# Experts' answers added onto the output in memory block by block; normalised columns kept for the mixing part; constants waited for in two groups

## The chip, the cores and the metric

The kernel runs on one core of a Trainium2 chip (trn2). A core has TensorE (PE; PEld is its weight load), VectorE (DVE), ScalarE (ACT), GpSimd (POOL) and SyncE (SP), which run side by side and wait for each other on semaphores, and 16 DMA engines that move data between the on-chip memory and the device memory. The metric is the time of one execution in device microseconds; the median of several runs counts.

## The reference

Two decoder layers on `x`, 16 sequences of 128 tokens by 256, with a context of the same shape. Six parts, each on a layer-normalised `x` and added to it: sliding-window attention with 32 heads, cross attention, a router over 64 expert biases, an attention with a memory, a mixing part over all sequences, and a mixture of 8 experts of which each token takes two:

```python
x = x + _L0_attn_ref(_layernorm(x), ...)
x = x + _L0_xattn_ref(_layernorm(x), ctx_2048, ...)
x = x + _L0_ffn_ref(_layernorm(x), ...)
x = x + _L1_attn_ref(_layernorm(x), ...)
x = x + _L1_xattn_ref(_layernorm(x), ctx_2048, ctx_2048, ...)
x = x + _L1_ffn_ref(_layernorm(x), ...)
```

The mixing part forms one 128 by 128 matrix for each of two heads, from a sum over all 16 sequences, so no sequence can go through it before all have passed the four parts ahead of it:

```python
masked = scores * Dn[None, :, :, :]
A = jnp.maximum(jnp.abs(masked.sum(axis=0)), 1.0)
O = jnp.einsum('hst,bthe->bshe', A, V).reshape(b, s, dim)
Y = (O - mu) / jnp.sqrt(var + GN_EPS) * gn_gamma + gn_beta
return jax.nn.relu(x @ wg_w) * Y @ wo_w
```

The experts: the two largest of eight logits choose, a softmax over these two gives the weights, and each expert is `(silu(gate) * up) @ down`.

## The kernel before, in words

The program has three stages after the start.

**Start.** SP issues all loads: the first inputs, the weights of the first attention (semaphore `w_in`), then 30 loads of constants on one semaphore, `consts`. TensorE and VectorE wait until all 30 have landed (lines 879, 1335). SP then clears a scratch area in device memory of 19200 rows of 256 numbers, ten DMAs of 1920 KB (line 847).

**Attention part.** Eight turns, a loop, of two sequences each (index `u`). The order of the work on every engine is a table written out by hand (`TENSOR_TURN`, `VECTOR_TURN` and so on), in which the two sequences are interleaved; entries with a `+` belong to the next turn. `all_turns` runs the entries. At the end of its four parts a sequence is normalised for the mixing part, transposed by TensorE (`tr4`) and its columns are copied to `xT[u]` by `xTn(u, 4)`. They feed the sum over sequences, and the buffer is overwritten by `xTn(u, 1)` in the next turn. The sequence itself stays on the chip in `xall`.

**Mixing part.** Four turns of four sequences (`tensor_b`, `scalar_b`, `vector_b`, `pool_b`, `sync_b`). VectorE takes statistics of `xall` (b0), POOL makes the inverse roots, VectorE normalises (b0n), TensorE transposes (line 382), ScalarE copies the columns out (line 491), TensorE multiplies (b1). Then follow the group norm (b2, b2n), a second transpose and product, the addition to `xall` with new statistics (b4), the normalisation into `sent` (b4n), a third transpose and the logits (b3, copied by b6). Choosing the two experts of a turn's tokens (`chosen_of`) and finding their places (`slots_of`) is done in the turn behind it; POOL then scatters each sequence's normalised rows to their two places in the scratch, eight indirect DMAs a turn (`send`, line 744). Beside it SP loads two experts' weights a turn, which ScalarE (`w_high`, lines 495 and 496) and VectorE (`w_low`, lines 639 and 641) split into high and low halves of 16 bits. VectorE's low half waits for ScalarE's, and the next load of a buffer waits for the low half.

**Expert part.** The scratch holds each expert's tokens in blocks of 128 rows, 39 blocks at most. For each block SP loads the rows (line 793), TensorE transposes them and multiplies by the expert's weights, ScalarE copies the answer out (`answer`, line 531), and SP writes it back over the block's rows (line 797). When all 39 are written, POOL gathers each sequence's two answers, 32 indirect DMAs (line 767), VectorE adds them to `xall` with their weights (line 727), and SP stores the output in four pieces (line 808).

The weights of the two answers are made once, after the last turn, on VectorE and ScalarE (lines 690 to 694 and 507). A step `apart` is a semaphore increment on an engine that keeps two of its operations in order.

## Time and profile before

| | |
|---|---|
| median of 3 runs | 1888.0 us (1886.93 to 1888.16) |
| the profiled execution | 1885.38 us, of which the span from first to last instruction is 1883.6 |
| granted clock of TensorE, mean over the span | 0.781 of full speed |
| busy: PE, PEld | 1360.4 us (72%), 1031.4 us (55%) |
| busy: DVE, ACT, POOL | 1290.3 us (69%), 654.8 us (35%), 208.7 us (11%) |
| device memory | 36.40 MB read, 31.06 MB written |
| start, until TensorE's first instruction | 38.4 us |

The shares are averages over stages with different limits. A stage is read with the view of busy times in a window, and then with the timeline, which lists the instructions of all engines in order of time and, in brackets, how long an engine stood idle ahead of one and who released it. For a DMA the view by line gives the time from the start of its issue to its landing.

### The profile page before, as it was taken

Reading aid. Unit: us, or ns where it says so; the run is one execution under the profiler, and the core shown is the slowest. Engines: PE = TensorE matmul, PEld = TensorE weight load, DVE = VectorE, ACT = ScalarE, POOL = GpSimd, SP = SyncE. Lnnn points to the kernel's source line nnn. Section 1 sums busy time; section 2 is a strip of 40 time slices with the busy share of each in tenths; the row PEclk is TensorE's granted clock in tenths of the full one; section 3 lists DMA queues with packets and bytes.
Section 4 is the critical chain, followed back from the end, with each engine's and each line's share of the span. In section 5 each row is a group of like instructions: output and inputs, shape, how many; then the busy total and the mean of one; then the engine's idle time right before and its main releaser. Section 6 shows DMA issues by size and latency. Waiting matters only on the chain.

```text
span 1883.6 us, 37522 instructions
## 1 busy us (share of the span) xinstructions
PE 1360.4 (72%) x14598; PEld 1031.4 (55%) x14598; DVE 1290.3 (69%) x2573; ACT 654.8 (35%) x1530; POOL 208.7 (11%) x401
## 2 busy tenths in 40 slices
PE   1786777687678767786877687778776556399980
PEld 0674566566555645574656456556655345266650
DVE  3877697779677877877787769677876566533332
ACT  2234423433342345233423433343344223133330
POOL 1000001000000000000001000100000255500006
PEclk9896788688859875886689788868876666699995
DMA  9900000000000000000000000000000322111114
GB/s 349 311 2 1 8 8 1 1 13 2 1 1 14 2 1 1 13 2 1 2 13 2 1 13 3 1 1 2 2 1 1 119 105 90 45 60 57 61 46 132
DMA packets 47741, 70.10 MB, mean 37 GB/s; under 512 B 4736, under 2 KB 42048, under 8 KB 46016
## 3 DMA queue, kind: packets, MB, share of 16 engines
q1 hardware_dynamic: 44480, 59.08, 9.3%
q0 software_dynamic: 3072, 8.39, 1.3%
q8 instruction: 131, 2.15, 0.5%
q14 instruction: 58, 0.48, 0.1%
HBM read 36.40 MB, written 31.06 MB: 36 GB/s over the span
## 4 chain that ended last, share of the span: by engine, by line
issue 65%; PE 16%; DVE 8%; POOL 6%; ACT 2%; SPq 1%; DMA 0%; POOLq 0%; DVEq 0%; ACTq 0%
PE ps L863 12%; POOL rstd L1298 3%; POOL experts L767 2%; SPq L818 1%; POOL rstd L1297 1%; PE ps L867 1%; DVE experts L639 1%; PE ps L455 1%; PE ps L382 1%; PE ps L965 1%; ACT big L1216 1%; DVE ptf L1465 1%; PE ps L428 1%; ACT experts L495 0%; DVE ptf L597 0%
## 5 line engine op out<-in xcount | busy, mean ns | idle before, releaser
L1216 ACT ACTIVATE big<-ps,st 128x128 f32<-128x128 f32 x768 | 205.5, 407 | 206.4 <-DVE st L1543 206.4
L965 PE MATMUL ps<-ident,big 128*128 128x128 f32 x1024 | 185.5, 349 | 33.9 <-ACT big L1216 18.3
L1465 DVE TENSOR_TENSOR ptf<-ps,ptf 128x1024 f16<-128x1024 f32 x128 | 154.6, 1221 | 67.2 <-ACT ptf L1222 65.9
L965 PEld LDWEIGHTS ps<-ident,big 128*128 128x128 f32 x1024 | 164.5, 186 | 60.7 <-ACT big L1216 31.6
L1222 ACT ACTIVATE ptf<-ps 128x1024 f16<-128x1024 f32 x128 | 130.6, 1030 | 91.7 <-PE ps L965 91.7
L1297 POOL TENSOR_TENSOR rstd<-mv,eps 128x1 f32<-128x1 f32 x80 | 18.3, 229 | 1278.2 <-DVE mv L1356 1278.2
L1541 DVE TENSOR_REDUCE st<-ps 128x8 f32<-128x1024 f32 x96 | 116.9, 1218 | 35.5 <-PE ps L863 35.5
L863 PE MATMUL ps<-wo,qhl 128*128 128x256 f32 x512 | 119.3, 388 | 15.1 <-DVE qhl L1470 12.6
L863 PEld LDWEIGHTS ps<-wo,qhl 128*128 128x128 f32 x512 | 96.0, 192 | 32.3 <-issue 13.2
L863 PE MATMUL ps<-experts,ptf 128*128 x468 | 108.7, 382 | 0.0
L867 PE MATMUL ps<-xT_h,wq_h 128*128 128x128 f16 x512 | 90.8, 222 | 0.0
L1202 ACT ACTIVATE qhl<-big 128x1024 f16<-128x1024 f32 x32 | 33.8, 1057 | 163.6 <-DVE big L1430 161.2
L867 PE MATMUL ps<-xT_l,wq_h 128*128 128x128 f16 x512 | 90.2, 220 | 0.0
L867 PE MATMUL ps<-xT_h,wq_l 128*128 128x128 f16 x512 | 90.2, 220 | 0.0
L706 DVE TENSOR_TENSOR vall<-vall,ps 128x512 f32<-128x512 f32 x39 | 26.8, 688 | 91.4 <-ACT vall L519 91.4
L867 PE MATMUL ps<-k_h,qhl 32*128 32x64 f16 x2048 | 70.5, 212 | 19.6 <-DVE qhl L1434 12.4
L867 PEld LDWEIGHTS ps<-k_h,qhl 32*128 32x128 f16 x2048 | 65.8, 106 | 27.8 <-DVE qhl L1434 19.0
L888 PE MATMUL ps<-ident,xn 128*128 128x128 f32 x128 | 36.4, 378 | 59.8 <-DVE xn L1361 59.8
L863 PEld LDWEIGHTS ps<-experts,ptf 128*128 128x128 f16 x468 | 46.2, 99 | 47.5 <-issue 1.7
L863 PE MATMUL ps<-vp3h,ptf 128*128 128x9 f16 x1024 | 48.2, 169 | 32.2 <-DVE ptf L1465 32.1
L863 PEld LDWEIGHTS ps<-vp3h,ptf 128*128 128x128 f16 x1024 | 42.8, 100 | 50.7 <-DVE ptf L1465 50.7
L867 PE MATMUL ps<-k_l,qhl 32*128 32x64 f16 x1024 | 69.2, 212 | 0.0
(316 smaller groups left out, 3443.6 us busy)
## 6 DMA issues: line engine op xcount, KB each, us to landing
scratch<-mixT SPq DMA_DIRECT2D x10, 1920.0 KB, 16.7
big<-in_gu SPq DMA_DIRECT2D x8, 1024.0 KB, 5.1
ptf<-scratch SPq DMA_DIRECT2D x39, 128.0 KB, 2.0
scratch<-ptf SPq DMA_DIRECT2D x39, 128.0 KB, 1.7
kf<-in_dn SPq DMA_DIRECT2D x8, 512.0 KB, 6.0
xin<-in_x SPq DMA_DIRECT2D x16, 128.0 KB, 2.1
cin<-in_ctx SPq DMA_DIRECT2D x16, 128.0 KB, 2.6
big<-in_wq SPq DMA_DIRECT2D x2, 1024.0 KB, 6.3
```

Of the source, the lines that this page charges most:

```text
L767: pool.indirect_dma_start(back[b][k], None, scratch, bass.IndirectOffsetOnAxis(ap=slots[:, k, b:b + 1], axis=0))\
L863: return pe.matmul(o, l, r, start=start, stop=stop)
L867: return pe.matmul(o, l, r, start=start, stop=False, skip_group_check=True)
L888: m = pe.transpose(ps_f(u, bank, P, k * P), src[u][:, k * P:(k + 1) * P], ident[:])
L965: m = pe.transpose(ps_f(u, j // 4, P, (j % 4) * P), big[u][:, j * P:(j + 1) * P], ident[:])
L1202: f(d, b, ACT.Copy).then_inc(sig(f"q0h{h}", u), 1)
L1216: m = f(big[u][:, c], ps_all[u][:, c], ACT.Exp, scale=scale, bias=st32[u][:, 3, j:j + 1])
L1222: f(pt_h[u][:, c], ps_all[u][:, c], ACT.Copy).then_inc(sig(f"pt{n}h{h}", u), 1)
L1297: link(pool.tensor_tensor(y, var, eps[:, e:e + 1], ALU.add))
L1298: pool.tensor_tensor(y, y, minus_half, ALU.pow).then_inc(sig(done, u), 1)
L1465: S(u, tt(pt_l[u][:, c], ps_all[u][:, c], pt_h[u][:, c], ALU.subtract), f"pt{n}l{h}")
L1541: link(red(m_, p8, AX.X, ALU.max))
```

## The change

**Answers.** The output in device memory gets one more sequence's worth of rows, which takes the answers of the scratch rows that no token fills and is cut off on return. In every mixing turn SP stores the turn's four sequences of `xall` to the output after they have got the mixing part's result. A scratch row has four more numbers: the weight of the answer and the token's row in the output travel with the row. So there are two copies of each sent row (`parcel`), one with each weight: VectorE writes one as before, ScalarE copies the other (`b_twin`), and the weights are made turn by turn (`gate_exp`, `weights_of`). `answer` multiplies by the weight in its copy out of PSUM, and POOL adds the block's rows onto the output with an indirect DMA that adds (`compute_op=ALU.add`), each after the one before has landed (`landed`). The gathers, VectorE's additions, the writing back and the stores at the end are gone. A block's rows are now overwritten by the rows of six blocks later only after its accumulation has landed.

**Columns.** In the attention part SP stores each sequence's `xT[u]` to device memory (`normed`) after `xTn(u, 4)`; `xTn(u, 1)` of the next turn waits for that store. In the mixing part SP loads these columns for a turn ahead, and b0, b0n, their inverse roots, the transposes and the copies out are gone. The third transpose's columns go to `aT_b`, so that `xT_b` is free earlier, and b1 of a turn waits until the logits of the turn before are copied (`b_logits`).

**Constants.** Seven loads stay on `consts`; 25 are on `later`, which TensorE, VectorE and SP wait for: TensorE and VectorE ahead of the first stage that is not in `FIRST`, SP ahead of the clearing.

```diff
+RW, WEIGHT, PLACE = DM + 4, DM, DM + 1
...
         if ahead:
+            if later and name not in FIRST:
+                later()
+                later = None
             stages[name](u)
+    if later:
+        later()
...
-        n_consts = 16 + 2 + 9 + 3
+        n_consts, n_later = 4 + 1 + 1 + 1, 14 + 2 + 8 + 1
...
                 def b1(u):
-                    W("b_xT", u)
+                    pe.wait_ge(sig("b_normed", u), 16 * (it + 1))
+                    if it > 0:
+                        pe.wait_ge(sig("b_logits", u), it)
...
-                each(lambda u: tr(u, "b_tr", "b_ln", 1, xn_b))
                 each(b1, 0, 1)
...
-                for u in range(4):
-                    out_of_psum(u, "b_tr", xT_b, "b_xT")
+                if it > 0:
+                    gate_exp(it - 1)
                 w_high(0)
...
+                for u in range(4):
+                    f(parcel[1][u][:, 0:DM], sent[u], ACT.Copy).then_inc(sig("b_twin"), 1)
...
                 if j >= 3:
-                    act.wait_ge(sig(f"row_out{j % 3}"), 16 * (j // 3))
-                f(row_out[j % 3], ps_y(), ACT.Copy).then_inc(sig("c_yo"), 1)
+                    act.wait_ge(sig("landed"), 16 * (j - 2))
+                f(row_out[j % 3], ps_y(), ACT.Copy, scale=row_in[j % 6][:, WEIGHT:WEIGHT + 1]).then_inc(sig("c_yo"), 1)
...
+            def weights_of(it):
+                dve.wait_ge(sig("gate_exp"), it + 1)
+                e, total = [gate_w[:, n, 4 * it:4 * it + 4] for n in (0, 2)]
+                first = sent_w[0][:, :, WEIGHT]
+                link(ts(total, e, 1.0, None, ALU.add))
+                link(dve.reciprocal(first, total))
+                mark(tt(sent_w[1][:, :, WEIGHT], first[:, 0:2], e[:, 0:2], ALU.mult))
+                for u in (2, 3):
+                    mark(tt(parcel[1][u][:, WEIGHT:WEIGHT + 1], first[:, u:u + 1], e[:, u:u + 1], ALU.mult))
+
             def slots_of(it):
+                weights_of(it)
                 dve.wait_ge(sig("b_ranks"), it + 1)
...
-                each(b0)
-                each(b0n)
                 if it > 0:
                     chosen_of(it - 1)
...
                 each(b4n)
+                places()
                 each(b6)
...
-            for g in range(4):
-                dve.wait_ge(sig(f"back{g}"), 128)
-                for k in range(2):
-                    for b in range(4 * g, 4 * g + 4):
-                        last = stt(xall[:, b, :], back[b][k], gate_w[:, 1 + k, b:b + 1], xall[:, b, :], ALU.mult, ALU.add)
...
-            for b in range(NSEQ):
-                for k in range(2):
-                    pool.indirect_dma_start(back[b][k], None, scratch,
-                                            bass.IndirectOffsetOnAxis(ap=slots[:, k, b:b + 1], axis=0))\
-                        .then_inc(sig(f"back{b // 4}"), 16)
+            pool.wait_ge(sig("stored"), 16 * (BTURNS + 1))
+            for j in range(NB):
+                pool.wait_ge(sig("c_yo"), j + 1)
+                if j >= 1:
+                    pool.wait_ge(sig("landed"), 16 * j)
+                place = row_in[j % 6][:, PLACE:PLACE + 1].bitcast(I32)
+                pool.indirect_dma_start(out_rows, bass.IndirectOffsetOnAxis(ap=place, axis=0), row_out[j % 3], None,
+                                        compute_op=ALU.add).then_inc(sig("landed"), 16)
...
+            def columns(it):
+                for u in range(4):
+                    if it > 0:
+                        sp.wait_ge(sig("b_mix", u), at("b_mix", it - 1, u))
+                    sp.dma_start(xT_b[u], kept[4 * it + u]).then_inc(sig("b_normed", u), 16)
...
+            columns(0)
             for it in range(BTURNS):
                 for p in range(2):
                     if it > 0:
                         sp.wait_ge(sig(f"w{p}_lo"), it)
                     load(p, 2 * it + p)
+                if it + 1 < BTURNS:
+                    columns(it + 1)
+                for u in range(4):
+                    sp.wait_ge(sig("b_var5", u), at("b_var5", it, u))
+                sp.dma_start(outs[:, 4 * it:4 * it + 4, :], xall[:, 4 * it:4 * it + 4, :]).then_inc(sig("stored"), 16)
...
                 if j >= 6:
-                    sp.wait_ge(sig("c_xT"), j - 5)
+                    sp.wait_ge(sig("landed"), 16 * (j - 5))
...
-            sp.wait_ge(sig("zeros"), 9)
+            sp.wait_ge(sig("later"), 16 * n_later)
...
+            def keep(u, it, place):
+                sp.wait_ge(sig("xT4", u), at("xT4", it, u))
+                sp.dma_start(normed[place, u].rearrange("o p d -> (o p) d"), xT[u][:].rearrange("p k t -> p (k t)"))\
+                    .then_inc(sig("kept", u), 16)
...
             def xTn(u, n):
                 W(f"tr{n}", u)
+                if n == 1:
+                    dve.wait_ge(sig("kept", u), turn[u] * 16 + 1)
+                    apart(dve)
```

How the instructions stand. On TensorE, from a mixing turn's logits (`gw`, the weights of the gate) to the next turn's products of the mixing matrix (`vall`, the values) before:

```order
L863 MATMUL ps1<-gw,ptf1 128x8 [waits s_b_columns3]
L863 MATMUL ps1<-gw,ptf1 128x8
L382 MATMUL ps0<-ident,xn0 128x128 [waits s_b_rows0]
L382 MATMUL ps0<-ident,xn0 128x128
L382 MATMUL ps0<-ident,xn1 128x128 [waits s_b_rows1]
L382 MATMUL ps0<-ident,xn1 128x128
L382 MATMUL ps1<-ident,ptf0 128x128 [waits s_b_rows2]
L382 MATMUL ps1<-ident,ptf0 128x128
L382 MATMUL ps1<-ident,ptf1 128x128 [waits s_b_rows3]
L382 MATMUL ps1<-ident,ptf1 128x128
L863 MATMUL ps0<-vall,mixT 128x128 [waits s_mixT,s_b_columns0]
L863 MATMUL ps0<-vall,mixT 128x128
```

and the same place with the change (`blank` is the tile that now holds the mixing matrix):

```order
L900 MATMUL ps1<-gw,ptf1 128x8 [waits s_b_columns3]
L900 MATMUL ps1<-gw,ptf1 128x8
L900 MATMUL ps0<-vall,blank 128x128 [waits s_mixT,s_b_logits0,s_b_normed0]
L900 MATMUL ps0<-vall,blank 128x128
L900 MATMUL ps0<-wgo,xT0 128x256 x2
```

The eight transposes between are gone; the products stand directly behind the logits and wait for the copied logits and the loaded columns. On SP, the end of a mixing turn and the loads of the next turn's expert weights before:

```order
L774 DMA big0<-in_gu 128x2048 [waits s_w0_lo]
L775 DMA kf0<-in_dn 128x1024
L774 DMA big1<-in_gu 128x2048 [waits s_w1_lo]
L775 DMA kf1<-in_dn 128x1024
L774 DMA big0<-in_gu 128x2048 [waits s_w0_lo]
```

and with the change:

```order
L807 DMA xT0<-normed 128x256 [waits s_b_product0]
L807 DMA xT1<-normed 128x256 [waits s_b_product1]
L807 DMA ptf0<-normed 128x256 [waits s_b_product2]
L807 DMA ptf1<-normed 128x256 [waits s_b_product3]
L820 DMA out_0<-xall 128x4x256 [waits s_b_var2,s_b_var3,s_b_var1,s_b_var0]
L794 DMA big0<-in_gu 128x2048 [waits s_w0_lo]
L795 DMA kf0<-in_dn 128x1024
L794 DMA big1<-in_gu 128x2048 [waits s_w1_lo]
L795 DMA kf1<-in_dn 128x1024
```

The weights' loads, which waited for the low half alone, now also stand behind the output's store and its wait for the turn's last statistics. On POOL, behind the last scatters, before:

```order
L744 DMA scratch<-cT1,slots 19200x256 x2
L744 DMA scratch<-ptf0,slots 19200x256 x2
L744 DMA scratch<-ptf1,slots 19200x256 x2
L767 DMA experts<-scratch,slots 128x256 [waits s_row_out2,s_row_out1,s_row_out0]
L767 DMA experts<-scratch,slots 128x256 x31
L139 UNCONDITIONAL_BRANCH
```

and with the change:

```order
L765 DMA scratch<-ptf0,slots 19200x260
L765 DMA scratch<-rows,slots 19200x260
L765 DMA scratch<-ptf1,slots 19200x260
L788 DMA out_0<-ptf1,ptf0 2176x256 [waits s_c_yo,s_stored]
L788 DMA out_0<-ptf1,ptf0 2176x256 [waits s_landed,s_c_yo] x38
L149 UNCONDITIONAL_BRANCH
```

The 32 gathers, which waited once for all answers, have become 39 accumulations, each of which waits for its own answer and for the landing of the one before.

## Rows read from the trace of the kernel before

**Rows 1.** The page: its first line, and GB/s moved in 40 slices of the span.
```profile
span 1883.6 us, 37522 instructions
...
GB/s 349 311 2 1 8 8 1 1 13 2 1 1 14 2 1 1 13 2 1 2 13 2 1 13 3 1 1 2 2 1 1 119 105 90 45 60 57 61 46 132
```

**Rows 2.** Stages: length, busy us (instructions) of each engine, PEclk, DMA share, GB/s.
```profile
1474.00:1648.00 174.00, 89.97 (x372) 72.83 (x372) 112.84 (x321) 40.72 (x65) 84.37 (x128) 0.66 0.26 97
...
1648.00:1832.00 184.00, 180.15 (x1170) 118.79 (x1170) 66.71 (x117) 69.57 (x157) 0.00 (x0) 0.98 0.18 56
```

**Rows 3.** Timeline, ACT, expert part: start us, us, engine, line, operation, count [idle before].
```profile
1663.60 0.38 ACT L531 ACTIVATE ptf<-ps 128x256 f32<-128x256 f32 x1 [0.66 <-PE ps L863]
...
1668.15 0.39 ACT L531 ACTIVATE ptf<-ps 128x256 f32<-128x256 f32 x1 [0.66 <-PE ps L863]
...
1827.36 0.39 ACT L531 ACTIVATE ptf<-ps 128x256 f32<-128x256 f32 x1 [0.66 <-PE ps L863]
...
1831.65 0.38 ACT L531 ACTIVATE ptf<-ps 128x256 f32<-128x256 f32 x1 [1.76 <-PE ps L863]
```

**Rows 4.** Line 767, the gathers: POOL ns min/median/max, first and last start; landing.
```profile
L767 POOL DMA_INDIRECT experts<-scratch,slots x32: 942/946/1148, 1834.6 to 1874.1; - x32
...
DMA to landing us min/median/max: 2.7/2.8/3.9
```

**Rows 5.** Timeline at the last scatters, and landing of all scatters (line 744).
```profile
1634.43 0.17 DVE L587 CAST slots<-slot_f 128x8 int32<-128x8 f32 x1
...
1634.89 1.04 POOL L744 DMA_INDIRECT scratch<-cT,slots  x1 [9.60 <-DVE slots L587]
...
DMA to landing us min/median/max: 2.4/2.4/6.0
```

**Rows 6.** Timeline, DVE, end of mixing turn 0 and head of turn 1.
```profile
1507.52 0.18 DVE L599 BATCH_NORM_AGGREGATE ptf<-ptf 128x2 f32<-128x6 f32 x1
...
1513.28 0.17 DVE L633 COPY lg<-ps 128x8 f32<-128x8 f32 x1 [0.69 <-PE ps L863]
...
1517.94 0.18 DVE L565 TENSOR_REDUCE tops<-lg 128x4 f32<-128x32 f32 x1
...
1521.42 0.43 DVE L597 BATCH_NORM_STATS2 bst<-ps 128x6 f32<-128x256 f32 x1 [0.43 <-PE ps L863]
...
1522.73 0.43 DVE L597 BATCH_NORM_STATS2 bst<-ps 128x6 f32<-128x256 f32 x1 [0.55 <-PE ps L863]
...
1525.06 2.26 DVE L639 TENSOR_TENSOR experts<-big,experts 128x2048 f16<-128x2048 f32 x1
```

**Rows 7.** Timeline, DVE: the weights of the two answers, after the last turn.
```profile
1638.95 0.17 DVE L690 TENSOR_TENSOR gate_w<-tops 128x16 f32<-128x16 f32 x1
...
1640.02 0.21 DVE L694 TENSOR_TENSOR gate_w<-gate_w 128x16 f32<-128x16 f32 x1
```

**Rows 8.** Timeline, mixing turn 0: an issue, high half, low half of expert weights.
```profile
1474.65 0.42 SPq L775 DMA_DIRECT2D kf<-in_dn  x1
...
1482.07 1.04 ACT L496 ACTIVATE experts<-kf 128x1024 f16<-128x1024 f32 x1
...
1486.39 2.26 DVE L639 TENSOR_TENSOR experts<-big,experts 128x2048 f16<-128x2048 f32 x1
```

**Rows 9.** DMA issues by line: KB each, median us to landing.
```profile
kf<-in_dn SPq DMA_DIRECT2D x8, 512.0 KB, 6.0
...
out<-xall SPq DMA_DIRECT2D x4, 512.0 KB, 3.3
```

**Rows 10.** Timeline, start: wait for constants, clearing, second turn's input read.
```profile
33.71 0.07 DVE L1336 MEMSET sm<- 128x16 f32 x1 [1.17 <-DMA memw<-in_memw]
...
29.59 49.34 SPq L847 DMA_DIRECT2D scratch<-mixT  x10
...
203.13 0.43 DVE L1354 BATCH_NORM_STATS2 bst<-xin 128x6 f32<-128x256 f32 x1
```

**Rows 11.** Line 1354, statistics: who waited for it (us in all, times).
```profile
  DVE mv L1356: 1.7, 11
```

More of the change, by code:

```diff
@@ L66 @@
     "var": [f"var{n}" for n in range(5)], "ln": [f"ln{n}" for n in range(5)],
-    "xT": [f"xT{n}" for n in range(1, 5)], "b_var": [f"b_var{n}" for n in ("", "g", "5")],
+    "xT": [f"xT{n}" for n in range(1, 5)], "b_var": [f"b_var{n}" for n in "g5"],
     "rotated": ["k0r", "q0r0", "q0r1"], "split": ["xT0", "v0", "kv0_out", "q0_out0", "q0_out1"],
@@ L115, with all_turns @@
 """
-def all_turns(eng, own, order, stages, turn):
+FIRST = {"l0", "n0", "a0v", "k0", "v0", "k0l", "q1", "q2", "q3", "q4", "ql0", "ql1", "a0", "a1a", "a1b", "a1c", "a20",
+         "a21", "a22", "a23", "a3m", "a30", "a31", "a32", "a33", "T00", "T01", "a50", "a51", "a52", "a53"}
+def all_turns(eng, own, order, stages, turn, later=None):
     order = [(int(item[0]), item[1] == "+", item[2:]) for item in order.split()]
@@ L203, in program @@
         tri, route = sb("tri", [P, 2 * P], H16), sb("route", [P, 16 + NB + NE * NE])
-        scratch = nc.dram_tensor("scratch", (SLOTS, DM), F32, kind="Internal").ap()
+        normed = nc.dram_tensor("normed", (TURNS, 2, P, DM), F32, kind="Internal").ap()
+        scratch = nc.dram_tensor("scratch", (SLOTS, RW), F32, kind="Internal").ap()
         with ExitStack() as first_part:
@@ L316, in program @@
         PER = {"act": 0, "pool": 14, "pool_b": 12, "dve": 144, "dve_b": 44, "dve_c": 26}
-        sent = [x[:].rearrange("p k t -> p (k t)") for x in cT] + [x[:, 1792:2048] for x in ptf]
+        rows_f = rows[:].rearrange("p i d -> p (i d)")
+        sent_w = [rows_f[:, 0:4 * RW].rearrange("p (u c) -> p u c", c=RW),
+                  rows_f[:, 4 * RW:6 * RW].rearrange("p (u c) -> p u c", c=RW)]
+        parcel = [[rows_f[:, u * RW:(u + 1) * RW] for u in range(4)],
+                [rows_f[:, u * RW:(u + 1) * RW] for u in (4, 5)] + [x[:, 1560:1560 + RW] for x in ptf]]
+        sent = [x[:, 0:DM] for x in parcel[0]]
         stage_gu = [b[:] for b in big]
@@ L342, in program @@
         hTl = [v32[:, 2560 + n * 256:2560 + (n + 1) * 256].bitcast(H16) for n in range(2)]
-        e32 = experts[:].rearrange("p e n -> p (e n)")
-        back = [[e32[:, (2 * b + k) * 512:(2 * b + k + 1) * 512].bitcast(F32) for k in range(2)] for b in range(NSEQ)]
+        out_rows = out.rearrange("b t d -> (b t) d")
         def ps_b(u, bank, w=512, o=0):
@@ L487, in scalar_b, with gate_exp @@
         def scalar_b(act, f):
+            def gate_exp(it):
+                gap = gate_w[:, 0, 4 * it:4 * it + 4]
+                act.wait_ge(sig("gate_gap"), it + 1)
+                f(gap, gap, ACT.Exp).then_inc(sig("gate_exp"), 1)
             for it in range(BTURNS):
@@ L754, in pool_b @@
                 for u in range(4):
-                    rs(u, "", 0)
-                for u in range(4):
                     rs(u, "g", 2)
@@ L779, in sync_b @@
                 sp.wait_ge(sig("mixqkv_out", u), at("mixqkv_out", TURNS - 1, u))
+            kept = normed.rearrange("i u p d -> (i u) p d")
+            def columns(it):
[3 more added lines that the diff above has]
+                    sp.dma_start(xT_b[u], kept[4 * it + u]).then_inc(sig("b_normed", u), 16)
+            for u in range(2):
+                sp.wait_ge(sig("kept", u), 16 * TURNS + 1)
+            columns(0)
             for it in range(BTURNS):
@@ L856, in _ @@
                     sp.dma_start(cin[u][:], cs[nx, u].rearrange("o p d -> (o p) d")).then_inc(sig(f"x_in{u}"), 16)
+                for u in range(2):
+                    keep(u, it, bass.ds(it, 1))
+            for u in range(2):
+                keep(u, TURNS - 1, slice(TURNS - 1, TURNS))
             sync_b(sp)
@@ L1155, in _, with later @@
                 "tr4": lambda u: transposes_x(u, "tr4", 1, xn, "ln4"), "mx1": a31, "mx2": a32}
-            all_turns(pe, Own(pe, "pe_own", 0), TENSOR_TURN, stages, turn)
+            def later():
+                pe.wait_ge(sig("later"), 16 * n_later)
+            all_turns(pe, Own(pe, "pe_own", 0), TENSOR_TURN, stages, turn, later)
             tensor_b(pe, mm, mm3)
@@ L1320, in _ @@
             stt = dve.scalar_tensor_tensor
+            for u in range(2):
+                dve.sem_inc(sig("kept", u), 1)
             mark(dve.memset(acc[:], 0.0))
@@ L1671, in _ @@
                 "n4": lambda u: norm(u, 4, xr[u][:]), "xT4": lambda u: xTn(u, 4), "a32v": a32}
-            all_turns(dve, own, VECTOR_TURN, stages, turn)
+            all_turns(dve, own, VECTOR_TURN, stages, turn, later)
             vector_b(dve, own)
```

114 lines of the change are left out of this document (53 added, 61 removed).

## Prediction, made before the change was run

> **What bounds the kernel now.** I read the page's first lines, then the stages, then the timeline where each stage begins and ends. The span is 1883.6 us [rows 1]. The two late stages have different limits [rows 2]. In the mixing part, 1474 to 1648, TensorE is busy for 90 of 174 us and VectorE for 113: there the engines wait for each other in a chain, and what shortens the chain shortens the stage. In the expert part TensorE is busy for 180 of 184 us at a granted clock of 0.98, so nearly always at the level of 2.4 GHz: only less TensorE work would shorten it, and anything that comes round faster than one block is free. One block comes round every 4.55 us, from the first answer's copy at 1663.60 to the second's at 1668.15 [rows 3]. After the last copy (1831.65 + 0.38 = 1832.03) 51.6 us remain to the end of the span. They are 32 gathers, one after the other on POOL from 1834.6 to 1874.1, some 1.25 us apart, each landing 2.8 us after its issue began [rows 4], and the adds and stores behind them. Nothing of TensorE's runs there.
>
> **Part 1, the tail.** Removed: the 32 gathers, the 32 adds, the four stores at the end and the 39 stores of answers. In their place 39 indirect DMAs add a block's answers onto the output in memory, each issued when its copy is done and when the DMA before it has landed. So the price is one accumulation's full period, issue to landing to next issue, set against the 4.55 us of a block. No row shows an accumulating DMA. The nearest is the scatter of the mixing part: the same instruction on the same queue, 128 rows of 1 KB to memory, landing 2.4 us after its start; it starts 0.3 us after its releaser (cast of the slots done at 1634.43 + 0.17, send at 1634.89) [rows 5]. Lower bound: the add costs nothing, 0.3 + 2.4 = 2.7 us. Upper bound: a whole gather has to land before a whole scatter, 0.3 + 2.8 + 2.4 = 5.5 us. I take the scatter plus half a gather, 0.3 + 2.4 + 1.4 = 4.1 us, nearer to the scatter, because the gather's descriptor writing on POOL (0.95 us [rows 4]) and its completion are in the scatter's 2.4 already, and what is added is a read within the same transfer.
>
> The rows show a latency, hardly a transfer: 128 KB in 2.4 us is 55 GB/s, while the page's first slice moved 349 GB/s [rows 1]. The Trainium skill (Collectives: The Full Stack, section "Why ReduceScatter is half of AllGather") says that an add in the DMA path costs no cycles of its own but needs two source reads, so that the read side carries twice the bytes. Taken as a rate, at the slice's 349 GB/s, that would add under 0.4 us, a period near 3.1, and the sum below would come out 3 us lower; taken as a second latency it is my upper bound.
>
> At 4.1 us the accumulations fit under the 4.55 of a block; TensorE's work is the cover, and it leaves 0.45. At the end the copies come faster, so the last three accumulations line up: the third from last copy ends at 1827.36 + 0.39 = 1827.75 [rows 3], three periods give 1840.05, and the final wait some 0.3: 1840.4, which is 43.2 us before the old end. Behind the new wait on POOL stands only the next accumulation. On SP the load of a block's rows now waits until the accumulation six blocks earlier has landed; that is two blocks of slack, so nothing. The weight by which the answer's copy now multiplies costs nothing in a copy of 0.38 us.
>
> **Part 2, the mixing turns.** Removed from each of four turns: statistics, inverse roots, normalisation, eight transposes and four copies. Added: four loads of kept columns by SP, a turn ahead; the gap and five small operations for the weights; four copies of places; four copies of rows on ScalarE; one store. In turns 1 to 3 VectorE ends its last logits copy at 1513.28 + 0.17 = 1513.45 and begins to choose experts only at 1517.94; the 4.5 us between are what goes [rows 6]. On the way to the weights' low half, which began at 1525.06, VectorE also waited 0.43 and 0.55 us for TensorE's products [rows 6]; these now start before the choosing, and that idling goes too, 1.0 us. The gap and the weights cost at most what they did at the old place, from 1638.95 to 1640.02 + 0.21, 1.3 us [rows 7]. Net 4.5 + 1.0 - 1.3 = 4.2 us a turn, 12.6 for three. The copies of places lie in VectorE's wait for the logits, ScalarE's in its idle time.
>
> The cover here is thin. The expert weights of turns 1 to 3 are now loaded only after the output's store, which waits for the last statistics, done at 1507.52 + 0.18 [rows 6]: two issues of 0.42 [rows 8], then 6.0 us for the later of the two loads [rows 9], so at about 1514.5, or 1517.8 if the store's 3.3 us lie ahead of it. ScalarE can use them once the choosing (3.05 us, 1517.94 to 1521.42 - 0.43), the gap and the exponential (some 0.5) are through, at 1517.0. So at worst they are 0.8 late. The two high halves take some 3 us (1.04 for 1024 elements [rows 8], about twice that for 2048) and would have ended at 1520.0, 0.9 before the low half's new place at 1520.9: just enough.
>
> Turn 0 gains less. SP issues four column loads, 0.42 us each, before the weights; ScalarE's high halves then end near 1485.2 instead of 1482.07 + 1.04, with some of the columns' 0.5 MB ahead of them, and the low half starts there instead of at 1486.39 [rows 8]: 1.2 us. In the last turn the weights stand ahead of the slots instead of behind the block table: 1.3 us more. Sum of part 2: 12.6 + 1.2 - 1.3 = 12.5 us.
>
> **Part 3, the start.** VectorE idled 1.17 us for the last constant [rows 10]; that leaves the path, 1.2 us. The clearing of the scratch, 49 us of issues from 29.59 on, now starts when all constants are there, some 5 us later, with rows 16 bytes longer. The second turn's inputs are queued behind it and are read at 203 [rows 10]; over 100 us cover that. If the cover were gone, every microsecond of delay would count.
>
> **Part 4, the attention part.** Sixteen copies of the last columns get a store behind them, and sixteen of the first columns a wait, for a store that is most of a turn old, and one more step on VectorE. The existing step of that kind shows as 1.7 us over 11 times, 0.15 each [rows 11]: between 0 and 2.4 us; I take 1.0, since VectorE is not always the last.
>
> **Sum.** 43.2 + 12.5 + 1.2 - 1.0 = 55.9 us. The span becomes 1827.7; the profiled execution has 1.8 us outside it (1885.38 against 1883.6), which gives 1829.5; the median of the runs shown, 1888.0, lies 2.6 above that execution. Predicted: 1832.1 us, 3.0% faster.
>
> **Rivals.** With what stands before it moved 12.7 us ahead, a chain of accumulations that is slower than the blocks starts at 1663.60 + 0.38 - 12.7, and the span ends at 1651.6 + 39 periods; times are 4.4 above spans.
>
> *Accumulations bind, still faster.* Between 4.55 and 5.85 us they replace TensorE as the bound of the expert part, at 3.9 us for each 0.1. At 5.1, twice the scatter's landing, the time is 1854.9; at my upper bound of 5.5 it is 1870.5. For it: only 0.45 of slack. Against it: half a gather is in my period already.
>
> *Accumulations bind, and the kernel is slower.* The point is 5.95 us, where 39 periods use up all that was won. The scatter's longest landing was 6.0 us against a median of 2.4 [rows 5]. If the eight rows that each of 16 DMA engines gets have their reads and writes done strictly one after another, every accumulation could look like that: a period of 6.3 us, a span of 1897.3, 1901.7 us. Against it: the scatter's median shows no such queue.
>
> *The mixing turns give nothing.* The weights arrive behind the store, and with the second pair's 1.5 MB interleaved another 4.5 us later at 349 GB/s; then turns 1 to 3 stay as long as they were: 1844.7. For it: the margin of 0.1 us in the worst case above. Against it: the first pair is issued first.
>
> **Chances.** Forecast 0.49; accumulations bind, still faster 0.24; mixing gives nothing 0.10; accumulations near the break-even point, 5.85 to 6.05 us, 0.04; slower 0.13. About 0.2% (3.8 us) is what a measurement of this kernel can tell from no change. So faster 0.83, the same 0.04, slower 0.13. The range starts at 1820 (an add that costs nothing ends 4 to 5 us earlier, and the other terms may be 7 too small) and reaches to 1871, the upper bound of the first rival; what it leaves out is the slower case and the break-even.
>
> **What would show it.** Right: copies of the answer every 4.55 us, each accumulation landed before the next copy ends, at most 10 us between the last copy and the end; the choosing of experts right behind the last logits copy, the low half of the weights some 7 us after it; the first transposes 1.2 us earlier. Wrong: TensorE idle in every block and the answer's copy waiting for a landing (accumulations bind), or ScalarE waiting for weights at the head of the mixing turns. The prediction falls if an accumulation's period is over 4.55 us.

## The result, and the profile after

| | before | after |
|---|---|---|
| median (runs) | 1887.47 us (4; 1886.74 to 1888.16) | 1838.59 us (4; 1832.11 to 1840.49) |
| profiled execution, span | 1885.38, 1883.6 us | 1832.11, 1830.3 us |

The ratio is 0.9735, 95% interval 0.9711 to 0.9759: 2.65% faster. 1832.1 was predicted; the median is 6.5 us above it. The profiled execution is the fastest of the four, so it is read for its parts, not for its sum.

The stages after, from the view of windows (length, busy time of PE, PEld, DVE, ACT, POOL, then granted clock, DMA share, GB/s); they answer to [rows 2]:

```profile
1470.00:1649.00 179.00, 97.10 (x407) 75.80 (x408) 106.27 (x318) 45.66 (x79) 70.33 (x96) 0.67 0.34 123
1649.00:1818.00 169.00, 167.25 (x1104) 111.19 (x1102) 61.95 (x108) 67.64 (x147) 57.44 (x37) 1.00 0.36 56
1818.00:1831.00 13.00, 0.00 (x0) 0.00 (x0) 0.00 (x0) 0.00 (x0) 3.10 (x2) 0.61 0.17 20
```

The borders differ from those of [rows 2], whose second window begins before the first answer; counted alike, from the end of the attention part to the first answer, the mixing part is some 10 us shorter (table below). The expert part still belongs to TensorE, and 13 us are left behind it. The new line 788, the accumulations (duration on GpSimd, who ended GpSimd's idle time before them, landing after issue):

```profile
L788 POOL DMA_INDIRECT out<-ptf x39: 1542/1551/1610, 1650.0 to 1822.6; - x39
...
  ACT ptf L554: 88.6, 24
  DMA out<-ptf: 45.6, 15
...
DMA to landing us min/median/max: 3.5/3.8/4.4
```

24 of 39 accumulations started when their answer's copy was done, 15 only when the accumulation before had landed. A landing takes 3.8 us, and 38 periods from 1650.0 to 1822.6 make 4.54 us each, against 4.55 for a block. So the chain of accumulations is not hidden with room to spare: it runs at the blocks' own pace.

The end, from the view of the chain of work that ended last (start, length, what):

```profile
1817.44 0.46 ACT ptf L554
1817.90 0.38 issue
1818.28 3.61 DMA out<-ptf
...
1822.41 1.77 POOLq L149
```

The accumulation from 1818.28 lands at 1821.89; the next, the last, starts 0.75 us after that (1822.64). In the windows of 0.5 us (the last two figures of a row are DMA share and GB/s) its data has been moved by 1826.0:

```profile
1824.50:1825.00 0.50, 0.00 (x0) 0.00 (x0) 0.00 (x0) 0.00 (x0) 0.00 (x0) 0.50 0.88 47
1825.00:1825.50 0.50, 0.00 (x0) 0.00 (x0) 0.00 (x0) 0.00 (x0) 0.00 (x0) 0.50 0.73 96
1825.50:1826.00 0.50, 0.00 (x0) 0.00 (x0) 0.00 (x0) 0.00 (x0) 0.00 (x0) 0.50 0.78 119
1826.00:1826.50 0.50, 0.00 (x0) 0.00 (x0) 0.00 (x0) 0.00 (x0) 0.00 (x0) 0.50 0.01 0
```

The span ends at 1830.3, 4.3 us later. What the profile shows in this time is a drain, the last wait of GpSimd's queue; the view of line 149 has it from 1822.4 on, 7650 ns long, so until 1830.1 (duration in ns, first and last start):

```profile
L149 POOLq DRAIN  x1: 7650/7650/7650, 1822.4 to 1822.4; - x1
```

In the kernel before the last data moved in the slice from 1882.50, the span ended at 1883.6, and GpSimd's drain had ended at 1859.9 + 20.5 = 1880.4, under the adds and stores:

```profile
L139 POOLq DRAIN  x1: 20472/20472/20472, 1859.9 to 1859.9; - x1
```

The head of mixing turn 1 (timeline, VectorE), which answers to [rows 6]:

```profile
1508.60 0.17 DVE L669 COPY lg<-ps 128x8 f32<-128x8 f32 x1 [0.69 <-PE ps L900]
1508.91 0.19 DVE L588 TENSOR_REDUCE tops<-lg 128x4 f32<-128x32 f32 x1
...
1513.86 0.43 DVE L632 BATCH_NORM_STATS2 bst<-ps 128x6 f32<-128x256 f32 x1 [1.14 <-PE ps L900]
1514.54 0.14 DVE L607 TENSOR_SCALAR gate_w<-gate_w 128x4 f32<-128x4 f32 x1
...
1516.83 2.26 DVE L675 TENSOR_TENSOR experts<-big,experts 128x2048 f16<-128x2048 f32 x1
```

The choosing follows the last logits copy at once, and the low half starts 8.1 us after that copy's end, where it was 11.6. ScalarE does not wait for weights here; its exponential waits for VectorE and the high half follows in the same breath:

```profile
1512.08 0.21 ACT L508 ACTIVATE gate_w<-gate_w 128x4 f32<-128x4 f32 x1 [5.09 <-DVE gate_w L601]
1512.19 1.89 ACT L517 ACTIVATE experts<-big 128x2048 f16<-128x2048 f32 x1
```

### The profile page after: what moved, and what is told of

Read it like the earlier page. It is cut to its first block, busy times and chain, and to the rows that moved or that the text cites. A ratio compares the mean times of both kernels' runs of the same rounds, so it can differ in the third digit from the quotient of the medians.

```text
span 1830.3 us, 37451 instructions
## 1 busy us (share of the span) xinstructions
PE 1352.7 (74%) x14566; PEld 1024.7 (56%) x14566; DVE 1266.0 (69%) x2529; ACT 657.9 (36%) x1533; POOL 224.3 (12%) x375
## 3 DMA queue, kind: packets, MB, share of 16 engines
q8 instruction: 131, 2.15, 0.5%
## 4 chain that ended last, share of the span: by engine, by line
issue 66%; PE 15%; DVE 8%; POOL 4%; ACT 3%; DMA 2%; POOLq 0%; SPq 0%; DVEq 0%; ACTq 0%
PE ps L900 11%; POOL rstd L1337 3%; POOL rstd L1336 1%; DMA out<-ptf 1%; PE ps L904 1%; DVE experts L675 1%; PE ps L472 1%; ACT big L1256 1%; PE ps L1002 1%; DMA ptf<-in_spread 1%; PE ps L398 1%; DVE ptf L1509 1%; ACT experts L517 0%; PE ps L445 0%; DMA kf<-in_dn 0%
## 5 line engine op out<-in xcount | busy, mean ns | idle before, releaser
L1002 PE MATMUL ps<-ident,big 128*128 128x128 f32 x1024 | 183.7, 347 | 34.6 <-ACT big L1256 18.3
L900 PE MATMUL ps<-experts,ptf 128*128 x312 | 100.4, 383 | 0.0
L904 PE MATMUL ps<-k_h,qhl 32*128 32x64 f16 x2048 | 70.5, 212 | 17.4 <-DVE qhl L1478 12.5
L788 POOL DMA_INDIRECT out<-ptf x39 | 60.5, 1552 | 134.2 <-ACT ptf L554 88.6
```

Of the source, the lines that this page charges most:

```text
L788: pool.indirect_dma_start(out_rows, bass.IndirectOffsetOnAxis(ap=place, axis=0), row_out[j % 3], None, compute_op=ALU.add).then_inc(sig("l ...
L900: return pe.matmul(o, l, r, start=start, stop=stop)
L904: return pe.matmul(o, l, r, start=start, stop=False, skip_group_check=True)
L1002: m = pe.transpose(ps_f(u, j // 4, P, (j % 4) * P), big[u][:, j * P:(j + 1) * P], ident[:])
```

## The experiments

Twelve runs were made, ten of them of edited kernels. In the code cuts `...` stands for what is left out. The table splits each profiled span, by the timeline, at the end of the attention part (`mixT` written) and the ends of the first and last copy of an answer; "period" is the mean from the first accumulation's start to the last's.

| profile | attention ends | to first answer | to last answer | to the end | period |
|---|---|---|---|---|---|
| before | 1474.2 | 189.8 | 168.05 | 51.5 | |
| e8, before again | 1477.5 | 188.9 | 168.05 | 51.7 | |
| after | 1470.1 | 179.2 | 168.65 | 12.4 | 4.54 |
| e1, after again | 1473.1 | 179.2 | 169.6 | 12.6 | 4.57 |
| e2, no add | 1476.8 | 179.1 | 168.2 | 9.2 | 4.46 |
| e3, longer period | 1475.1 | 178.2 | 197.8 | 19.7 | 5.48 |
| e4, weights first | 1473.5 | 181.0 | 170.1 | 13.7 | 4.62 |
| e5, early loads | 1475.9 | 181.1 | 169.9 | 12.7 | 4.58 |
| e6, recomputed | 1472.4 | 205.5 | 168.9 | 13.0 | 4.56 |
| e7, two left out | 1473.6 | 179.3 | 170.3 | 4.4 | 4.62 |
| e9, early by unit | 1474.9 | 174.7 | 168.6 | 12.6 | 4.55 |
| e10, recomputed, mended | 1473.6 | 193.2 | 168.3 | 13.0 | 4.55 |
| e11, one group | 1470.3 | 178.3 | 168.9 | 12.5 | 4.55 |
| e12, put aside | 1478.0 | 175.7 | 168.2 | 15.6 | 4.62 |

**e1 and e8: where the spread comes from.** Neither kernel is edited.

> The changed kernel once more, for its spread. Theory (the chain of accumulations runs at about the pace of the blocks, 4.4 to 4.8 us each, so small differences in landing decide whether it binds): times again spread over 1831 to 1841 us, and in a profile whose span is longer than 1830.3 us the accumulations wait for a landing more often than 15 times of 39, with the extra time between the first answer's copy and the end. Rival (the granted clock of the attention part differs between executions): the extra time lies before 1470 us, and the accumulations wait for a landing about as often as in the first profile.

> The kernel before once more, one look. Theory (the end of the attention part differs by some us from execution to execution in either kernel, which is the spread): its attention part ends between 1471 and 1478 us, as the changed kernel's five profiles do (1470.1 to 1476.8), and from there to the end it needs the same 409.3 us to within 1 us. Rival (the change itself made the attention part's end vary): it ends within 0.5 us of 1474.2.

e1: median 1837.82 us (1836.32 to 1839.67, 5 runs). Its span is 4.2 us longer than the first profile's; 3.1 of that lie before the end of the attention part and 0.9 in the expert part, and only 8 accumulations waited for a landing. The rival was right in the place of the larger part, but its cause, the granted clock, is not borne out: over the first 1470 us it is 0.78 in both profiles. 1.3 of the 3.1 us lie in the start, before TensorE's first instruction (37.15 and 38.41). e8: the kernel before shows the same, 3.2 us between two profiles; its rest was 408.6 us where 409.3 had been. The end of the attention part wanders from 1470.1 to 1478.0 us over all profiles, so no term of a microsecond can be read from it. What makes it wander stays open.

**e2: no add.**

```diff
-pool.indirect_dma_start(out_rows, bass.IndirectOffsetOnAxis(ap=place, axis=0), row_out[j % 3], None,
-                        compute_op=ALU.add).then_inc(sig("landed"), 16)
+pool.indirect_dma_start(out_rows, bass.IndirectOffsetOnAxis(ap=place, axis=0), row_out[j % 3], None).then_inc(sig("landed"), 16)
```

> The answers are written by the same indirect DMA without the add; left out is the addition, so a token keeps the answer that was written last. Theory (the add's price is in the period of the chain): the GpSimd instruction falls from 1.55 to some 0.95 us and the landing from 3.8 to some 2.4 us, no accumulation waits for a landing before the last three, the median is 1827 to 1830 us, and the runs agree to 0.2% again. Rival (the clock or the start sets the spread): the median is only 3 to 4 us lower than the changed kernel's, 1834 to 1836 us, and the spread stays at 0.4%.

Median 1833.73 us (1831.12 to 1835.55). Line 788 of this kernel:

```profile
L788 POOL DMA_INDIRECT out<-ptf x39: 958/958/961, 1656.7 to 1826.3; - x39
...
  ACT ptf L554: 149.4, 37
  DMA out<-ptf: 4.4, 2
...
DMA to landing us min/median/max: 2.4/2.4/3.8
```

The add costs 0.6 us on GpSimd and 1.4 us of landing, as expected; without it the chain has room, and the copies come every 4.55 us without exception, up to the faster ones at the end. But the median fell by 4.1 us against e1, not by 8 to 10, and the runs spread by 0.24% (0.18% in e1): the rival was nearer on the time. By the profiles 3.3 us of the gain lie behind the last answer (12.5 to 9.2), the rest in the expert part. Where accumulations stand in line, at the end, two plain ones follow each other in 3.15 us with a landing of 2.4: again some 0.75 us from a landing to the next start. And the span still ends 7.1 us after the last start, with GpSimd's drain up to about 1833.1:

```profile
L149 POOLq DRAIN  x1: 7059/7059/7059, 1826.1 to 1826.1; - x1
```

**e3: a longer period.**

```diff
+for k in range(2):
+    own.link(pool.tensor_tensor(rstd_b[0][:, 0:1], mv_b[0][:, 1:2], minus_half, ALU.pow))
 place = row_in[j % 6][:, PLACE:PLACE + 1].bitcast(I32)
```

> Two small linked GpSimd operations of 0.55 us each ahead of every accumulation, after its waits. The period of the chain becomes 4.45 plus some 1.3 = 5.75 us. Theory (beyond 4.55 us the chain is the bound of the expert part, and 39 periods set the end): TensorE idles in every block, the answer's copy waits for landings, and the time is about 38 x (5.75 - 4.54) = 46 us more than the changed kernel's fastest, 1875 to 1885 us, about where the kernel before stands. Rival (slack in the row buffers hides it): under 10 us more, 1840 to 1848 us.

Median 1872.27 us (1870.65 to 1872.49). The period became 5.48, not 5.75, and 38 x (5.48 - 4.57) = 34.6 us is what the time rose by (34.5 above e1). So from e1's period to this one every tenth cost 3.8 us, where the prediction's first rival had 3.9. TensorE is held up through the row loads, which wait for the landing six blocks earlier, here from 1700 to 1800 us (waits of TensorE; us, times, longest):

```profile
PE ps L445 <- DMA ptf<-scratch: 12.1, 13, 2.1
```

**e7: the last two accumulations left out.**

```diff
-for j in range(NB):
+for j in range(NB - 2):
     pool.wait_ge(sig("c_yo"), j + 1)
```

> The last two of the 39 accumulations are left out, so the last two blocks' answers are missing from the output. Theory (the end is the last accumulation's start, plus 1.55 us of GpSimd, plus some 6 us until GpSimd's queue has run dry, whatever the landing): the last accumulation starts some 0.5 us after the third from last copy of the answer, and the span ends 7.7 us later, 8.7 us earlier than the changed kernel's: some 1829 us. Rival (the end hangs on the copies of the answer and a fixed stretch behind them): the span still ends some 12 us after the last copy, 1837 us.

Median 1827.97 us (1822.59 to 1830.57), some 10 us less. The last start was 1820.0 and the span ended at 1827.5, 7.5 us later, though the last copy of an answer was as late as 1823.1. In e1, e2, e3, e4, e7 and e12 the end comes 7.7, 7.1, 7.7, 7.7, 7.5 and 7.7 us after the last start. Less the instruction itself (1.55 to 1.6 us, 0.96 in e2) that is 5.9 to 6.1 us every time, whether the landing takes 3.8 or 2.4. So the end hangs on GpSimd's last indirect DMA and not on its landing or on the copies. In the kernel before, the drain ended 5.4 us behind the last gather (1874.1 + 0.95 [rows 4] to 1880.4, by the line above), and 3.2 us before the end of the span, so it cost nothing there.

**e4: weights first.** In turn 0 the first pair of expert weights is issued ahead of the columns, and a turn's output store behind the next turn's weight loads.

```diff
-columns(0)
 for it in range(BTURNS):
     for p in range(2):
...
         load(p, 2 * it + p)
+        if it == 0 and p == 0:
+            columns(0)
+    if it > 0:
+        store(it - 1)
...
```

> The first pair of expert weights of turn 0 is issued ahead of the kept columns, and the output's store of a turn behind the weight loads of the next turn. Theory from the trace of the changed kernel (ScalarE waits for the weights in turn 0 alone, and VectorE 2.59 us for ScalarE there): turn 0's low half begins 1.5 to 2.6 us earlier, turns 1 to 3 stay at 34.4 to 35.2 us, and the time falls by 2 us, which the spread hides. Rival (the weights behind the store hold the turns up): turns 1 to 3 become 0.5 to 1 us shorter each, 4 to 5 us in all.

Median 1840.46 us (1837.55 to 1841.66): no gain. The weights came earlier (ScalarE's high half starts 6.2 us behind the end of the attention part, 8.7 in the changed kernel), but now the columns stand behind 1.5 MB, and VectorE waited for the first product 9.55 us instead of 5.12:

```profile
1479.69 1.91 ACT L517 ACTIVATE experts<-big 128x2048 f16<-128x2048 f32 x1 [9.19 <-DMA kf<-in_dn]
...
1483.12 0.43 DVE L632 BATCH_NORM_STATS2 bst<-ps 128x6 f32<-128x256 f32 x1 [9.55 <-PE ps L906]
```

Turns 1 to 3 took 35.0, 34.6 and 34.4 us between their low halves, as in the changed kernel (35.1, 34.7, 34.4): the store ahead of the weights costs nothing there.

**e5 and e9: early loads for turn 0.** Each unit's columns and weights are loaded when that unit's last attention products are done; e5 in the order 0, 1, e9 in the order 1, 0, with unit 1's buffers for the first two columns and the first weights.

```diff
-for u in range(2):
+for u in (1, 0):
     keep(u, TURNS - 1, slice(TURNS - 1, TURNS))
+    sync_first(sp, u)
```

> For turn 0, the kept columns and the expert weights of each unit are loaded as soon as that unit's last attention products are done (unit 0's some 25 us before the mixing part, unit 1's some 2 us before), where they waited for the end of the whole attention part; ScalarE's first high half waits for that end by itself. Theory (turn 0 of the changed kernel waits for these loads: VectorE 5.1 us for the first product and 2.6 to 3.7 us for the high half): the first low half begins some 7 us after the end of the attention part, where 10.9 to 12.7 us were measured, and the time falls by 4 us, to 1833 to 1834 us. Rival (the products at the low granted clock are the limit of turn 0 anyway): the low half begins 10 us or more after it, under 1.5 us gained.

> As the run of the early loads, mended by what it showed: unit 1 is done with its last attention turn some 28 us before unit 0, so unit 1's stores and loads now come first, into unit 1's buffers, and they are the first two columns and the first pair of weights of turn 0. Theory (turn 0 waits for these loads): the first product starts at the end of the attention part, the first low half some 7 to 8 us after it instead of 11 to 12.7, and the time falls by 4 us, to some 1834 us. Rival (the products at the low granted clock limit turn 0): under 1.5 us gained.

e5: median 1838.98 us, nothing gained; unit 0 ends last, SP stood waiting for it, and unit 1's loads were issued only at 1481.9. e9: median 1834.14 us (1832.72 to 1838.04), ratio to before 0.9730 (0.9714 to 0.9746). First the changed kernel's turn 0, which began at 1470.1:

```profile
1475.28 0.43 DVE L632 BATCH_NORM_STATS2 bst<-ps 128x6 f32<-128x256 f32 x1 [5.12 <-PE ps L900]
...
1478.80 1.91 ACT L517 ACTIVATE experts<-big 128x2048 f16<-128x2048 f32 x1 [11.71 <-DMA kf<-in_dn]
...
1481.69 2.29 DVE L675 TENSOR_TENSOR experts<-big,experts 128x2048 f16<-128x2048 f32 x1 [2.59 <-ACT experts L518]
```

and e9's, which began at 1474.9:

```profile
1474.97 1.91 ACT L518 ACTIVATE experts<-big 128x2048 f16<-128x2048 f32 x1 [3.01 <-DVE blank L578]
1475.08 1.19 PE L908 MATMUL ps<-vall,blank 128*128 128x128 f32 x4 [1.85 <-DVE blank L578]
...
1482.36 2.26 DVE L678 TENSOR_TENSOR experts<-big,experts 128x2048 f16<-128x2048 f32 x1
```

7.4 us to the low half instead of 11.6 and 12.7 (the changed kernel's two profiles), and 4.5 us less from the attention part's end to the first answer. The medians (e1's and e9's) differ by 3.7 us; the runs of the two kernels still overlap.

**e6 and e10: the normalisation back.** The statistics, transposes and copies of the kernel before, in the changed kernel; e10 also moves the exponential. The cut shows e10 against e6, in ScalarE's turn:

```diff
-if it > 0:
-    gate_exp(it - 1)
 for u in range(4):
...
     out_of_psum(u, "b_tr", xT_b, "b_xT")
+if it > 0:
+    gate_exp(it - 1)
```

> The kept columns are not loaded; statistics, inverse roots, normalisation, transposes and copies are back in every mixing turn, all else is as in the changed kernel. Theory (the kept columns are worth what stood between the last logits copy and the choosing): turns 1 to 3 grow from 34.4 to 35.2 us to 38.7 to 39.4 us each, turn 0 moves by at most 1 us, the time is 12 to 14 us above the changed kernel's, some 1850 us. Rival (the weights behind the store hold the turns): turns 1 to 3 grow by less than 2 us each, 1842 us.

> As the run with the normalisation back, with one line moved: ScalarE's exponential of the weights stands behind the copies of the normalised columns, where it stood ahead of them and let them wait for the choosing. Theory (the 44 us turns of that run were this order, not the normalisation): the turns come back to 38 to 39.5 us, and the time to some 1850 us. Rival (the loads of expert weights behind the output's store hold the turns): they stay above 42 us.

e6: median 1864.36 us, turns of 44 us, which neither theory had. Its ScalarE and TensorE in turn 1:

```profile
1518.72 0.21 ACT L509 ACTIVATE gate_w<-gate_w 128x4 f32<-128x4 f32 x1 [9.68 <-DVE gate_w L606]
1518.83 0.64 ACT L514 ACTIVATE xT<-ps 128x256 f32<-128x256 f32 x2
1519.25 1.22 PE L912 MATMUL ps<-vall,blank 128*128 128x128 f32 x4 [2.86 <-ACT xT L514]
```

My edit had put the exponential, which waits for the choosing, ahead of the copies that the products need. With the order mended, e10's turns take 39.4, 40.2 and 38.9 us and its median is 1853.03 us (1850.09 to 1857.90), 15 us above the changed kernel, 14.0 of them in the mixing part. That is the worth of the kept columns. Against the kernel before, e10's mixing part is 3.9 us longer (193.2 against the mean of 189.3): that is what the rest of the change (weights, copies of rows, the store) costs there.

**e11: one group of constants.**

```diff
-if later and name not in FIRST:
+if later:
```

> TensorE and VectorE wait for the second group of constants at the first step instead of at the first step that needs one. Theory (the start gains what VectorE waited for the last constant): the first transposes start 1.2 to 1.3 us later than in the changed kernel, at some 38.4 us. Rival (the wait was hidden): they start at 37.2 us as before. If the second group lands much later than the old last constant did, because the clearing's source is one of them, more than 1.3 us.

1831.75 us, one run. The first transposes came at 37.39 us instead of 37.15: only the one operation of 0.25 us that had moved. The second group was complete at 34.3, and the first step that now waited for it came at 34.65. The rival was nearer. So if the split gains 1.2 us, it is by keeping the second group's constants out of the wait at 32.7, ahead of ScalarE's copies; that wait this run did not put back.

**e12: weight and place put aside**, on top of e9.

```diff
+cp(aside[:, j, :], row_in[j % 6][:, WEIGHT:WEIGHT + 2]).then_inc(sig("c_xl"), 1)
...
 def rows_in(j):
     if j >= 6:
-        sp.wait_ge(sig("landed"), 16 * (j - 5))
+        sp.wait_ge(sig("c_xl"), 2 * j - 10)
```

> The mended early loads, and beside them VectorE copies each row's weight and place (two columns) out of the row buffer, so that the load of a later block's rows waits for that copy, as it waited for the transposes in the kernel before, and no longer for the landing of the accumulation six blocks earlier. Theory (the stretches of 4.6 to 6.3 us between two answer copies, one to four in each profile of the accumulating kernels and none with plain writes, are TensorE waiting for rows whose load waited for a late landing): every copy comes 4.55 us after the one before, first to last copy takes 168.1 to 168.4 us where 168.6 to 170.3 were measured, and the time falls by some 1 us against the early loads, to 1833 us. Rival (a late landing holds the answer's three buffers, or TensorE is late for another reason, such as instructions): the long stretches stay, 168.6 us or more.

Median 1835.21 us (1830.25 to 1839.40), ratio 0.9725 (0.9709 to 0.9741). The theory was right on the place: every copy of an answer, up to the last three, came 4.55 us after the one before, and 168.2 us passed from first to last. But nothing was gained:

```profile
L794 POOL DMA_INDIRECT out<-ptf,aside x39: 1542/1550/1609, 1654.5 to 1829.9; - x39
...
  DMA out<-ptf,aside: 116.4, 38
```

Now all 38 later accumulations waited for a landing, and the last started 7.95 us behind the end of its copy, where it was 4.93 in e9. Of these 3.0 us, 0.4 are the time that TensorE no longer stood (168.6 to 168.2); the rest is the chain's own pace, 38 x (4.62 - 4.55), since the landings of this profile took longer, which the edit doesn't explain. So the chain itself is the longest path here, and copies that come earlier only wait. Of the kernels with several runs that compute everything, e12 and e9 have the lowest medians; between them the runs don't decide.

## Why the prediction was right, and where it was wrong

**Direction and mechanism.** The gathers, the adds and the work that made the normalised columns once more were on the path, and their going is the gain. From the last answer to the end it is 51.6 to 12.5 us, read from the traces (no run put the gathers back); in the mixing part 189.3 to 179.2 (means of two profiles each), which e10 confirms. Of the signs named as right, the pace of the copies and the place of the choosing are there, and the first transposes came 1.3 us earlier in the first profile, though not in e1. Three are not: 15 of 39 accumulations started only when the one before had landed, so that one landed after the next copy's end, where only the last few were forecast to line up; the end came 12.4 us after the last copy instead of at most 10; and the low half came 8.1 us after the last logits copy instead of some 7. By its own test, that it falls if the period is over 4.55 us, the forecast stands on the edge: 4.54 in the first profile, 4.57 in e1. That the chain runs at just the blocks' pace is luck: it was forecast with room, and at e3's slope each further tenth would have cost 3.8 us.

**Part 1, the tail: mis-sized by 4 to 6 us.** Three terms failed, and a small one with them. *The period* was put at 0.3 + 2.4 + 1.4 = 4.1. The landing came out as guessed: 3.8 is 2.4 + 1.4, and e2 shows both pieces; that the add's 1.4 is half a gather, as the prediction reasoned, no run shows, so the match is partly luck. The 0.3 was wrong: it came from a wait on VectorE [rows 5], but from a landing to the next start it is 0.75. The period is so 3.8 + 0.75, some 4.55, and *not under the block's by 0.45*: this sentence fell. In seven of the ten profiles that add at this pace, one to three periods were longer still (5.1 to 6.1 us; none with plain writes). From the first to the last copy 168.3 to 170.3 us passed (168.2 in e12), where plain writes needed 168.2, and in e1, e4, e5 and e7 TensorE's waits name row loads for 0.8 to 1.4 us of it. "Two blocks of slack, so nothing" was a miss of that size. So what holds is the first rival at its lower end, where it costs next to nothing; e3 shows its slope. *"The final wait some 0.3"* was the larger miss: 4 us pass behind the last landing, since the end comes 6 us after GpSimd's last indirect DMA instruction, at the end of its drain. And the weight in the answer's copy, put at nothing, made it 0.46 us instead of 0.38; the last three copies come 2.24 us apart instead of 2.15, some 0.2 us in all.

**The Trainium skill's rule** (Collectives: The Full Stack, section "The bandwidth ceiling: the fold count and why AG ≠ RS ≠ AR", paragraph "Why ReduceScatter is half of AllGather": no cycles for the add, two source reads, stated there of the reduce step of a collective) had been taken as a rate, a period near 3.1, or as a second latency, 5.5. The trace agrees with neither: 4.54, nearer to the second.

**Part 2, the mixing turns: 10.1 instead of 12.5.** The three turns gave 12.5 (low half of turn 0 to that of turn 3: 116.5 and 116.0 before, 104.2 and 103.3 after) against 12.6. That is in part luck: turn 1 of the first two profiles gave 3.5 (11.6 to 8.1 above) where 4.2 a turn was put, and the turns of the kernel before vary from 37.9 to 39.7 us. Of the terms in turn 1, the gap went as forecast and the weights cost 0.7 instead of 1.3. But the idling for TensorE did not go: the products begin right behind the logits, and VectorE still waited 1.14 us instead of 0.43 + 0.55. The granted clock goes with it: over the products of the first two sequences of turn 1 (before, then after) it was 0.68 and 0.52, the second nearly all at the level of 1.2 GHz, and they took 4.1 and 5.4 us:

```profile
1518.64:1522.70 4.06, 4.06 (x23) 3.51 (x22) 2.62 (x13) 3.33 (x4) 0.36 (x2) 0.68 0.02 4
...
1508.40:1513.80 5.40, 5.40 (x23) 4.51 (x23) 3.39 (x18) 1.72 (x2) 0.74 (x2) 0.52 1.00 401
```

In turns 1 to 3 the same products took 3.3 to 4.7 us before (both profiles) and 3.5 to 4.7 in e10, both with transposes just ahead of them; in the changed kernel (both profiles) 4.5 to 5.4. So this cost goes with the transposes' absence; by what way, no run isolates. Turn 0 gave nothing (10.6 and 12.2 us to the low half before, 10.9 to 12.7 in the profiles with the changed kernel's turn 0), where 1.2 was put; e9 shows what its loads held back. The last turn lost 1.0 to 2.3 where 1.3 was put. The thin cover of the weights held, and so the third rival fell: by the rows above, and by e4.

**Part 3, the start.** 1.28 us in the first profile; in e1 the whole start came 1.3 us later and the transposes at 38.41. The wait is gone in both, but its worth is below what the start wanders by: TensorE's first instruction came at 38.4 and 40.9 in the two profiles of the kernel before, at 36.8 to 40.2 in the others. The clearing, later by 5 us, disturbed nothing that shows.

**Part 4, the attention part.** The predicted 1.0 us is smaller than the 8 us by which its end wanders. In the first profile and in e1 no engine's idle time ended with the landing of one of the sixteen stores; what the added step on VectorE costs stays open.

**The sum.** By medians 48.7 us were gained (1886.5 against 1837.8 in e1's comparison) and 55.9 predicted. Of the missing 7, 4 are the stretch at the end, 2.4 the mixing part, and 0.6 and 1.5 (first profile and e1) the chain.

## What to carry to other kernels

A serial chain of DMAs should be priced from start to start, with the landing and what follows it up to the next start (0.75 us here), and compared with its cover as a mean over all links, outliers included: at 4.54 to 4.62 against 4.55 it is already on the longest path. When work moves to the end of a program, look for what the old end was hiding; here GpSimd's drain, 6 us behind its last DMA. And a stall that is removed in front of such a chain (e12) gains nothing, since what comes earlier waits in line.

## What the runs showed of the hardware

An indirect DMA of 128 rows of 1 KB that adds takes GpSimd 1.55 us where the plain one takes 0.96, and lands after 3.8 us instead of 2.4. From a landing to the next accumulation's start 0.75 us pass. The last accumulation's data keeps the 16 DMA engines busy for 0.5 x (0.88 + 0.73 + 0.78) = 1.2 us by the windows above; e2's last plain one, of the same rows, for 0.5 x (0.38 + 0.35) = 0.37:

```profile
1827.50:1828.00 0.50, 0.00 (x0) 0.00 (x0) 0.00 (x0) 0.00 (x0) 0.00 (x0) 0.63 0.38 139
1828.00:1828.50 0.50, 0.00 (x0) 0.00 (x0) 0.00 (x0) 0.00 (x0) 0.00 (x0) 0.50 0.35 123
```

That is 3.3 times the engines' time for the same 131 KB by the rates of these rows (0.5 x (47 + 96 + 119) and 0.5 x (139 + 123)). Behind the last indirect DMA instruction of the kernels that end with one the span goes on for some 6 us, whether the landing takes 3.8 or 2.4 (e1 to e4, e7, e12); GpSimd's drain fills that time, and what it waits for the views don't show.
